# Layer 0 of the next block moved into tiles 0 and 1, and its follow-up steps placed anew, in a CIN and MLP kernel

## The chip, the cores and the metric

One core of a Trainium2 chip runs the whole program. The metric is the device time of one execution in microseconds (us). TensorE is called PE, VectorE DVE, ScalarE ACT, GpSimd POOL and SyncE SP.

## What is computed

A recommender tower. For each of 512 samples 39 rows of 16 numbers are gathered from 39 tables. Three layers of products of feature pairs follow, each summed with a filter matrix, then an MLP of three matrices. Cut to the core:

```python
e = stack([tbl_f[ids[:, f]] for f in range(39)], axis=1)      # 512 x 39 x 16
xk = e; outs = []
for W in [f0, f1, f2]:                                        # each gives 128 rows
    z = einsum('bfd,bgd->bfgd', e, xk).reshape(b, f * g, d)
    xk = einsum('bpd,pm->bmd', z, W)
    outs.append(xk)
h = concatenate([sum(concatenate(outs, 1), -1), dense_ctx], 1)
h = relu(h @ W_top1 + b_top1); h = relu(h @ W_top2 + b_top2)
y = h @ W_top3
```

## The kernel before

The 512 samples are worked in 16 blocks of 32. A block has 32 x 16 = 512 columns, and is cut into 4 tiles (t = 0 to 3) of 128 columns. The blocks form a software pipeline: while block b is in layer 1, layer 0 of block b + 1 is computed between its groups. Blocks 0, 14 and 15 are written out, blocks 1 to 13 are a loop. Block 15 has no successor, so it carries no layer 0 work.

**Layer 1** is most of the program. For each tile PE runs 10 groups (g = 0 to 9) of three matmuls: high part of x1 by high part of w1 (L791), high by low (L792), low by high (L795), into one PSUM bank. By the pattern `adaadadaad` groups 0, 2, 3, 5, 7, 8 go to ACT ("a" groups, three banks psa) and groups 1, 4, 6, 9 to DVE ("d" groups, two banks psd). A group that is done is scaled by the features x0c in four operations (three in g = 9): by ACT (L642) into `parts`, by DVE (L534) on top of what ACT has put there. A PE group waits until its bank has been read: an "a" group for the "a" group three before it, a "d" group for the "d" group two before it. After the fourth "d" group of a tile DVE sums the first half of `parts` (L505); it waits for all "a" and "d" groups of the tile. The second half is summed after the first "d" group of the next tile. Places below are written (t, g) for PE; the tables of ACT and DVE count their own groups, (t, n), so that ACT's n = 0 to 5 are g = 0, 2, 3, 5, 7, 8 and DVE's n = 0 to 3 are g = 1, 4, 6, 9.

**Layer 0** of block b + 1 is seven steps k = 0 to 6 on PE, placed by the table `L0_AT` behind a group. k = 0, 1, 6 are one fp32 matmul (L749; two records in the trace), k = 2 to 5 are three matmuls on split operands z0h and z0l (L744 to L746). `L0_END` is the step that closes the sum. Step 0 waits until all four x1l parts of block b are made, since they read the same bank ps0. `TURN_AT` places four transposes of x0. ACT makes z0h of k = 3, 4, 5 at `ZH_AT` and of k = 2, one block earlier, at `ZH_EARLY_AT` (L598); POOL makes z0l from them (L361) in a fixed order among its gathers (L345), its products z0 (L354) and x0d (L370).

**Behind layer 0** stands a chain of two engines: DVE sums ps0 (`SUM_AT`, L499), then ACT copies x1h of tile 0 (`HIGH_AT`, L613), DVE makes x1l of tile 0 (`LOW_AT`, L495), ACT x1h of tile 1, and so on; each waits for the one before. x1h and x1l of tile 3 follow in the next block, at ACT's (0, 0) and behind DVE's first group. ACT copies the x0c of the next block at `SCALARS_AT` (L621). Block 0 has tables of its own (`..._FIRST`) for all but `ZH_EARLY_AT` and `SCALARS_AT`.

Of the kernel before, what the change touches and what calls it, by code (L numbers as in the profile page):

```python
# [41 lines left out]
L0T = -(-SHIFTS // SPT)  # L42
# [15 lines left out]
assert all(p.count("a") == SLOTS and p.count("d") <= SLOTS for p in PATTERN)  # L58


L0_AT = {(0, 6): [0], (0, 8): [1], (0, 9): [2], (1, 0): [3], (1, 4): [4], (2, 2): [5], (2, 3): [6]}
L0_AT_FIRST = {(1, 6): [0], (1, 8): [1], (2, 0): [2], (2, 2): [3], (2, 4): [4], (2, 6): [5], (2, 8): [6]}
TURN_AT = (1, 1)
TURN_AT_FIRST = (1, 5)
WARMING = 3


SPLIT = [2, 3, 4, 5]
L0_END = 6
NS = len(SPLIT)  # L70
ZH_AT = {(0, 0): 3, (0, 3): 4, (1, 1): 5}
ZH_EARLY_AT = {(2, 5): 2}
assert sorted([*ZH_AT.values(), *ZH_EARLY_AT.values()]) == SPLIT


SUM_AT = (2, 0)
SUM_AT_FIRST = (3, 0)
HIGH_AT = {(2, 3): 0, (3, 1): 1, (3, 4): 2}
HIGH_AT_FIRST = {(3, 2): 0, (3, 3): 1, (3, 5): 2}
LOW_AT = {(2, 2): 0, (3, 0): 1, (3, 3): 2}  # L80
LOW_AT_FIRST = {(3, 1): 0, (3, 2): 1, (3, 3): 2}
SCALARS_AT = {(1, 0): 0, (1, 5): 1, (3, 5): 2}
PIECES = [(0, 2), (2, 4), (4, L0T)]
FIRST_PIECES = [(0, 1), (1, 3), (3, 5), (5, L0T)]
LAST = BB * (F - FPC * (CH - 1))
# [21 lines left out]
def starts(b):  # L107

    return isinstance(b, int) and b == 0


def in_halves(b):

    return not isinstance(b, int) or b >= 2


def build(nc, tables, ids, w0a, w0b, w1, w2, wt1, bt1, wt2, bt2, wt3, dense, mask, ident, out):
# [4 lines left out]
    with ExitStack() as ctx:  # L122
# [359 lines left out]
        def _(dve):  # L482
# [14 lines left out]
            def sum_cur0(b, at):  # L497
                dve.wait_ge(l0_steps, L0T * (b + 1))
                dve.tensor_reduce(s0[:, at], ps0[:, :].rearrange("p (b d) -> p b d", d=D), AX.X,  # L499
                                  ALU.add).then_inc(s0_summed, 1)  # L500
# [19 lines left out]
            def block_of(b, ahead, at=None):  # L520
                for t in range(TILES):
                    T = b * TILES + t
                    groups = [g for g in range(NG) if PATTERN[t][g] == "d"]
                    for n, g in enumerate(groups):
# [66 lines left out]
        def _(act):  # L591
            def pair_high_part(b, k):

                i = SPLIT.index(k)
                act.wait_ge(z0_ready, (b - 1) * L0T + k + 1)
                act.wait_ge(l0_steps, L0T * b)
                c = slice(COLS * i, COLS * i + COLS)
                act.activation(z0h[0:ROWS, c], pairs[0:ROWS, k, :], ACT.Copy).then_inc(z0h_ready, 1)  # L598

            def high_part(b, t):  # L600

                c = slice(128 * t, 128 * t + 128)
# [24 lines left out]

            def block_of(b, ahead, ahead2):
                for t in range(TILES):
                    T = b * TILES + t  # L630
                    groups = [g for g in range(NG) if PATTERN[t][g] == "a"]
                    for n, g in enumerate(groups):
# [95 lines left out]
        def _(pe):  # L728
            def layer0(b, k):

                if k == 0 and not starts(b):
                    pe.wait_ge(x1l_ready, b * TILES)
                if starts(b):
                    pe.wait_ge(z0_first, k + 1)
                else:
                    pe.wait_ge(z0_ready, (b - 1) * L0T + k + 1)
                if k in SPLIT and in_halves(b):

                    i = SPLIT.index(k)
                    pe.wait_ge(z0h_ready, (b - 2) * NS + i + 1)  # L740
                    pe.wait_ge(z0l_ready, (b - 2) * NS + i + 1)
                    c = slice(COLS * i, COLS * i + COLS)
                    w = slice(M * i, M * i + M)
                    pe.matmul(ps0[:, :], w0h[0:ROWS, w], z0h[0:ROWS, c], start=False, stop=False)  # L744
                    pe.matmul(ps0[:, :], w0h[0:ROWS, w], z0l[0:ROWS, c], start=False, stop=False)  # L745
                    pe.matmul(ps0[:, :], w0l[0:ROWS, w], z0h[0:ROWS, c], start=False, stop=(k == L0_END)).then_inc(l0_steps, 1)  # L746
                    return
                rows = F * len(range(SPT * k, min(SPT * k + SPT, SHIFTS)))
                pe.matmul(ps0[:, :], w0s[0:rows, k, :], pairs[0:rows, k, :], start=(k == 0), stop=(k == L0_END)).then_inc(l0_steps, 1)  # L749

# [21 lines left out]
            def block_of(b, ahead):  # L772
                for t in range(TILES):
                    T = b * TILES + t
                    d, a = D_OFF[t], A_OFF[t]
                    hi, lo = x1h[:, 128 * t:128 * t + 128], x1l[:, 128 * t:128 * t + 128]
                    pe.wait_ge(x1h_ready, T + 1)
                    for g in range(NG):
                        n = M * min(GF, F - GF * g)
                        c = slice(GF * M * g, GF * M * g + n)  # L780
                        if PATTERN[t][g] == "d":
                            y, full = psd[d % D_RING], y_d
                            if d >= D_RING or not starts(b):
                                pe.wait_ge(acc_steps, b * ND + d - D_RING + 1)
                            d += 1
                        else:
                            y, full = psa[a % A_RING], y_a
                            if a >= A_RING or not starts(b):
                                pe.wait_ge(act_prods, b * NA + a - A_RING + 1)
                            a += 1  # L790
                        pe.matmul(y[:, 0:n], hi, w1h[:, c], start=True, stop=False)  # L791
                        pe.matmul(y[:, 0:n], hi, w1l[:, c], start=False, stop=False)  # L792
                        if g == 0:
                            pe.wait_ge(x1l_ready, T + 1)
                        pe.matmul(y[:, 0:n], lo, w1h[:, c], start=False, stop=True).then_inc(full, 1)  # L795
                        if ahead:
                            l0_at = L0_AT_FIRST if starts(b) else L0_AT
                            for k in l0_at.get((t, g), []):
                                layer0(b + 1, k)
                            if (t, g) == (TURN_AT_FIRST if starts(b) else TURN_AT):  # L800
                                turn_x0(b + 1)
                        if g == NG - 1 and (t or not starts(b)):
                            grams(T - 1, (t - 1) % TILES)
# [5 lines left out]
                pe.matmul(ps0[:, :], w0s[0:ROWS, 0, :], w0s[0:ROWS, 0:4, :].rearrange("p t m -> p (t m)"), start=True, stop=True)  # L809
            pe.wait_ge(const_in, 16 * 5)  # L810
            turn_x0(0)
            for k in range(L0T):
                layer0(0, k)
            pe.wait_ge(w1h_ready, 3)
            pe.wait_ge(w1l_ready, 3)
# [2 lines left out]
            with pe.Fori(1, NBLK - 2) as b:  # L818
                block_of(b, True)
# [108 lines left out]
```

## Time and profile before

| | us |
|---|---|
| median of 3 runs | 678.79 |
| runs | 676.92 to 680.29 |
| profiled execution, its own time | 680.29 |
| its span | 678.5 |
| blocks 2 to 14, each | 35.4 to 35.5 |

The profiled execution took 680.29 us; its span runs from the first to the last instruction. The work before block 0 takes 41.0 us, block 0 takes 50.9 us, block 1 takes 36.0 us. PE is busy 94% of the span, DVE 79%, ACT 77%, POOL 63%. In the views below a merged row gives its start, its length, and in brackets how long the engine was idle before it and what released it.

### The profile page before, as it was taken

The numbers are of one execution on the slowest core, as the hardware profiler recorded it, in microseconds if no ns is written. First come the engines' busy times: TensorE is split into PE (matmuls) and PEld (weight loads), VectorE is DVE, ScalarE is ACT, GpSimd is POOL, SyncE is SP. The second block draws the span as 40 slices with busy tenths as digits, with TensorE's granted clock in tenths as the row PEclk, the third lists the DMA queues.
The fourth block names the chain that finished last, engine by engine and source line by source line (L and its number), as shares of the span: only waits on it lengthen the run. The fifth ranks groups of instructions, "written<-read, shape, count | busy, mean of one in ns | idle before, by whom it ended". The sixth has DMA issues, their size and how long they took to land.

```text
span 678.5 us, 11726 instructions
## 1 busy us (share of the span) xinstructions
PE 637.4 (94%) x2567; PEld 476.1 (70%) x2567; DVE 538.6 (79%) x1216; ACT 524.8 (77%) x1842; POOL 428.4 (63%) x416
## 2 busy tenths in 40 slices
PE   0568989999999999999999999999999999999998
PEld 0235757777777777777777777777777777775663
DVE  1435688979797979898988888898989797998870
ACT  1215597979898988898888888888979797898762
POOL 6876386868686869595959687786867542002430
PEclk9996999999999999999999999999999999999899
DMA  7550413132222222222212131313031230402000
GB/s 212 119 122 10 106 13 95 29 75 45 73 47 73 48 72 43 70 48 66 54 43 76 37 83 38 83 28 92 10 93 26 73 85 0 112 0 75 0 1 0
DMA packets 58220, 40.28 MB, mean 59 GB/s; under 512 B 36625, under 2 KB 41055, under 8 KB 58202
## 3 DMA queue, kind: packets, MB, share of 16 engines
q1 hardware_dynamic: 52376, 38.73, 22.8%
q0 software_dynamic: 5120, 1.29, 2.1%
q10 hardware_dynamic: 706, 0.06, 0.1%
q8 instruction: 6, 0.10, 0.1%
q14 instruction: 12, 0.10, 0.0%
HBM read 38.13 MB, written 1.94 MB: 59 GB/s over the span
## 4 chain that ended last, share of the span: by engine, by line
PE 84%; ACT 1%; DVE 1%; issue 1%; POOL 0%; DVEq 0%; ACTq 0%
PE psa L791 12%; PE psa L792 12%; PE psa L795 12%; PE psd L791 8%; PE psd L795 8%; PE psd L792 8%; PE ps L749 5%; PE psg L769 5%; PE ps L744 2%; PE ps L746 2%; PE ps L745 2%; PE psg L856 1%; PE psg L850 1%; PE psg L851 1%; PE psd L871 1%
## 5 line engine op out<-in xcount | busy, mean ns | idle before, releaser
L642 ACT ACTIVATE parts<-psa,x0c 128x128 f32<-128x128 f32 x1536 | 434.3, 424 | 76.3 <-PE psa L795 61.0
L534 DVE SCALAR_TENSOR_TENSOR parts<-psd,x0c,parts 128x128 f32<-128x128 f32 x960 | 265.3, 343 | 77.7 <-PE psd L795 50.3
L505 DVE TENSOR_REDUCE cur<-parts 128x64 f32<-128x1536 f32 x128 | 223.6, 1747 | 7.1 <-DVE parts L534 3.0
L791 PE MATMUL psa<-w1h,x1h 128*128 128x512 f32 x384 | 176.3, 459 | 5.0 <-ACT parts L642 4.5
L792 PE MATMUL psa<-w1l,x1h 128*128 128x512 f32 x384 | 152.4, 397 | 0.0
L795 PE MATMUL psa<-w1h,x1l 128*128 128x512 f32 x384 | 152.2, 396 | 0.0
L345 POOL DMA_INDIRECT emb<-tables,idx x130 | 126.3, 972 | 26.1 <-issue 24.4
L354 POOL TENSOR_TENSOR pairs<-x0t,pairs 117x512 f32<-117x512 f32 (+1 forms) x105 | 135.1, 1298 | 10.4 <-DMA x0t<-x_rows 9.4
L361 POOL TENSOR_TENSOR z0l<-pairs,z0h 117x512 fp32r<-117x512 f32 x56 | 72.8, 1300 | 101.5 <-ACT z0h L598 101.0
L791 PE MATMUL psd<-w1h,x1h 128*128 128x512 f32 (+1 forms) x256 | 113.1, 442 | 6.3 <-issue 4.9
L795 PE MATMUL psd<-w1h,x1l 128*128 128x512 f32 (+1 forms) x256 | 98.0, 383 | 0.0
L792 PE MATMUL psd<-w1l,x1h 128*128 128x512 f32 (+1 forms) x256 | 98.0, 383 | 0.0
L791 PEld LDWEIGHTS psa<-w1h,x1h 128*128 128x128 f32 x384 | 72.6, 189 | 30.0 <-ACT parts L642 7.5
L792 PEld LDWEIGHTS psa<-w1l,x1h 128*128 128x128 f32 x384 | 72.8, 190 | 22.1 <-issue 4.1
L795 PEld LDWEIGHTS psa<-w1h,x1l 128*128 128x128 f32 x384 | 72.6, 189 | 17.9
L370 POOL TENSOR_TENSOR x0d<-x0c,mask_sb 128x320 f32<-128x320 f32 x64 | 46.7, 730 | 49.9 <-PE psg L769 49.2
L791 PEld LDWEIGHTS psd<-w1h,x1h 128*128 128x128 f32 x256 | 48.4, 189 | 30.9 <-DVE parts L534 12.2
L792 PEld LDWEIGHTS psd<-w1l,x1h 128*128 128x128 f32 x256 | 48.6, 190 | 16.8 <-issue 7.5
L749 PE MATMUL ps<-pairs,w0s 117*128 117x512 f32 (+1 forms) x112 | 59.8, 624 | 0.3 <-issue 0.3
L795 PEld LDWEIGHTS psd<-w1h,x1l 128*128 128x128 f32 x256 | 48.5, 189 | 9.1
L769 PE MATMUL psg<-x0d,cur 128*128 128x320 f32 x128 | 45.0, 432 | 0.0
L598 ACT ACTIVATE z0h<-pairs 117x512 fp32r<-117x512 f32 x56 | 38.9, 694 | 3.4 <-POOL pairs L354 3.4
(83 smaller groups left out, 503.7 us busy)
## 6 DMA issues: line engine op xcount, KB each, us to landing
pairs<-x_rows SPq DMA_DIRECT2D x113, 156.0 KB
pairs<-x_rows SPq DMA_DIRECT2D x30, 234.0 KB
x0t<-x_rows SPq DMA_DIRECT2D x16, 234.0 KB
emb<-tables,idx POOLq DMA_INDIRECT x130
x_rows<-emb SPq DMA_DIRECT2D x13, 72.0 KB
wt_sb<-w_top SPq DMA_DIRECT2D x1, 768.0 KB, 6.0
parts<-w SPq DMA_DIRECT2D x1, 704.0 KB, 5.0
x_rows<-emb SPq DMA_DIRECT2D x13, 40.0 KB
```

Of the source, the lines that this page charges most:

```text
L345: pool.indirect_dma_start(emb[0:n, c, :], None, tables, bass.IndirectOffsetOnAxis(idx[0:n, c:c + 1], 0)).then_inc(gathered, 16)
L354: pool.tensor_tensor(pairs[0:rows, k, :], x0t[0:rows, :], pairs[0:rows, k, :], ALU.mult).then_inc(z0_ready, 1)
L361: pool.tensor_tensor(z0l[0:ROWS, c], pairs[0:ROWS, k, :], z0h[0:ROWS, c].bitcast(F32), ALU.subtract).then_inc(z0l_ready, 1)
L370: pool.tensor_tensor(x0d[:, t % 2, :, :], x0c[:, t, :].unsqueeze(1).to_broadcast([128, TB, FX]), mask_sb[:, :].unsqueeze(2).to_broadcast([ ...
L505: return dve.tensor_reduce(cur1[:, t % 2, first:end], terms[:, first:end, :, :], AX.XY, ALU.add)
L534: op = dve.scalar_tensor_tensor(acc, y[:, M * j:M * j + M], x0c[:, t, GF * g + j:GF * g + j + 1], acc, ALU.mult, ALU.add)
L642: op = act.activation(lanes(dst, j), y[:, M * j:M * j + M], ACT.Copy, scale=x0c[:, t, GF * g + j:GF * g + j + 1])
L749: pe.matmul(ps0[:, :], w0s[0:rows, k, :], pairs[0:rows, k, :], start=(k == 0), stop=(k == L0_END)).then_inc(l0_steps, 1)
L769: pe.matmul(psg[:, 0:TB * FX], cur1[:, t % 2, :], x0d[:, t % 2, :, :].rearrange("p b f -> p (b f)"), start=True, stop=True).then_inc(g2_do ...
L791: pe.matmul(y[:, 0:n], hi, w1h[:, c], start=True, stop=False)
L792: pe.matmul(y[:, 0:n], hi, w1l[:, c], start=False, stop=False)
L795: pe.matmul(y[:, 0:n], lo, w1h[:, c], start=False, stop=True).then_inc(full, 1)
```

## The change

Tables of placement are changed, and nothing else but the order in which PE takes the last two steps of layer 0. In a steady block:

| step | before | after |
|---|---|---|
| layer 0, k = 0, 1, 2 on PE | (0,6), (0,8), (0,9) | (0,5), (0,7), (0,9) |
| k = 3, 4 | (1,0), (1,4) | (1,1), (1,3) |
| k = 5, 6 | (2,2), (2,3), k = 6 last | (1,8), (1,5), k = 5 last |
| transposes | (1,1) | (0,8) |
| DVE sum of ps0, behind | first "d" group of tile 2 | third "d" group of tile 2 |
| x1h of tiles 0, 1, 2 on ACT, (t, n) | (2,3), (3,1), (3,4) | (2,4), (3,0), (3,2) |
| x1l of tiles 0, 1, 2 on DVE, (t, n) | (2,2), (3,0), (3,3) | (2,3), (3,0), (3,1) |
| x0c copies on ACT, (t, n) | (1,0), (1,5), (3,5) | (2,2), (2,3), (3,1) |
| z0h of k = 3, 4, 5 on ACT, (t, n) | (0,0), (0,3), (1,1) | (0,2), (0,4), (1,1) |
| z0h of k = 2 on ACT, (t, n) | (2,5) | (3,4) |

```diff
-L0_AT = {(0, 6): [0], (0, 8): [1], (0, 9): [2], (1, 0): [3], (1, 4): [4], (2, 2): [5], (2, 3): [6]}
+L0_AT = {(0, 5): 0, (0, 7): 1, (0, 9): 2, (1, 1): 3, (1, 3): 4, (1, 5): 6, (1, 8): 5}
...
-SUM_AT = (2, 0)
+SUM_AT, SUM_AT_FIRST = (2, 2), (3, 0)
...
             pe.wait_ge(const_in, 16 * 5)
             turn_x0(0)
-            for k in range(L0T):
+            for k in [*(k for k in range(L0T) if k != L0_END), L0_END]:
                 layer0(0, k)
```

On DVE, tiles 2 and 3 of block 14 (written out, so without the loop's register operations). L534 and L532 are the same line, the "d" groups; before:

```order
L534 SCALAR_TENSOR_TENSOR parts<-psd,x0c,parts 128x128 x4
L505 TENSOR_REDUCE cur<-parts 128x64
L499 TENSOR_REDUCE s<-ps 128x32
L534 SCALAR_TENSOR_TENSOR parts<-psd,x0c,parts 128x128 x8
L495 TENSOR_TENSOR x1l<-ps,x1h 128x128
L534 SCALAR_TENSOR_TENSOR parts<-psd,x0c,parts 128x128 x3
L505 TENSOR_REDUCE cur<-parts 128x64
L534 SCALAR_TENSOR_TENSOR parts<-psd,x0c,parts 128x128 x4
L505 TENSOR_REDUCE cur<-parts 128x64
L495 TENSOR_TENSOR x1l<-ps,x1h 128x128
```

and in the changed kernel:

```order
L532 SCALAR_TENSOR_TENSOR parts<-psd,x0c,parts 128x128 x4
L503 TENSOR_REDUCE cur<-parts 128x64
L532 SCALAR_TENSOR_TENSOR parts<-psd,x0c,parts 128x128 x8
L497 TENSOR_REDUCE s<-ps 128x32
L532 SCALAR_TENSOR_TENSOR parts<-psd,x0c,parts 128x128 x3
L493 TENSOR_TENSOR x1l<-ps,x1h 128x128
L503 TENSOR_REDUCE cur<-parts 128x64
L532 SCALAR_TENSOR_TENSOR parts<-psd,x0c,parts 128x128 x4
L503 TENSOR_REDUCE cur<-parts 128x64
L493 TENSOR_TENSOR x1l<-ps,x1h 128x128
L532 SCALAR_TENSOR_TENSOR parts<-psd,x0c,parts 128x128 x4
L493 TENSOR_TENSOR x1l<-ps,x1h 128x128
```

The sum has moved two "d" groups later, the x1l of tile 0 one, and the x1l of tile 2 two groups earlier.

On ACT, the same stretch of block 14 from the third "a" group of tile 2; L642 and L640 are the "a" groups, four operations each. Before:

```order
L642 ACTIVATE parts<-psa,x0c 128x128 x8
L613 ACTIVATE x1h<-ps 128x128
L642 ACTIVATE parts<-psa,x0c 128x128 x16
L625 ACTIVATE gram<-psg 128x40x8
L613 ACTIVATE x1h<-ps 128x128
L642 ACTIVATE parts<-psa,x0c 128x128 x12
L613 ACTIVATE x1h<-ps 128x128
```

and in the changed kernel:

```order
L640 ACTIVATE parts<-psa,x0c 128x128 x4
L619 ACTIVATE x0c<-pst 128x39
L640 ACTIVATE parts<-psa,x0c 128x128 x4
L619 ACTIVATE x0c<-pst 128x39
L640 ACTIVATE parts<-psa,x0c 128x128 x4
L611 ACTIVATE x1h<-ps 128x128
L640 ACTIVATE parts<-psa,x0c 128x128 x8
L611 ACTIVATE x1h<-ps 128x128
L640 ACTIVATE parts<-psa,x0c 128x128 x4
L623 ACTIVATE gram<-psg 128x40x8
L619 ACTIVATE x0c<-pst 128x39
```

Three x0c copies have come in, and the first x1h stands one group later, ahead of the last "a" group of tile 2.

On PE, block 14, tile 2 before, where two steps of layer 0 stand between layer 1 groups:

```order
L791 MATMUL psa<-w1h,x1h 128x512
L792 MATMUL psa<-w1l,x1h 128x512
L795 MATMUL psa<-w1h,x1l 128x512
L744 MATMUL ps<-z0h,w0h 128x512
L745 MATMUL ps<-z0l,w0h 128x512
L746 MATMUL ps<-z0h,w0l 128x512
L791 MATMUL psa<-w1h,x1h 128x512
L792 MATMUL psa<-w1l,x1h 128x512
L795 MATMUL psa<-w1h,x1l 128x512
L749 MATMUL ps<-pairs,w0s 128x512
```

In the changed kernel tiles 2 and 3 hold layer 1 groups and the gram matmuls (L769) alone.

## Rows read from the trace of the kernel before

**Rows 1.** The page: busy engines, and the granted clock in 40 slices.

```profile
PE 637.4 (94%) x2567; PEld 476.1 (70%) x2567; DVE 538.6 (79%) x1216; ACT 524.8 (77%) x1842; POOL 428.4 (63%) x416
...
PEclk9996999999999999999999999999999999999899
```

**Rows 2.** Busy time by stretch: block 7, its tiles 0, 2, 3, then tile 2 of block 15.

```profile
core 0: us, PE busy (x) PEld busy (x) DVE busy (x) ACT busy (x) POOL busy (x), PEclk, DMA share, GB/s
305.18:340.62 35.44, 35.44 (x152) 27.56 (x151) 31.00 (x75) 30.57 (x114) 26.96 (x27) 1.00 0.24 58
305.18:314.96 9.78, 9.78 (x42) 7.29 (x40) 8.49 (x23) 8.97 (x34) 8.19 (x9) 1.00 0.15 19
324.13:333.07 8.94, 8.94 (x40) 6.93 (x38) 8.21 (x20) 7.41 (x29) 8.39 (x9) 1.00 0.35 81
333.07:340.62 7.55, 7.55 (x34) 5.87 (x33) 7.43 (x19) 7.44 (x30) 7.01 (x7) 1.00 0.06 5
603.92:611.31 7.39, 7.39 (x35) 5.88 (x33) 7.30 (x19) 6.82 (x27) 0.72 (x1) 1.00 0.00 0
```

**Rows 3.** PE in order of time: end of block 7; then block 15's last group of tile 2.

```profile
338.91 0.39 PE L791 MATMUL psa<-w1h,x1h 128*128 128x512 f32 x1
339.38 0.40 PE L795 MATMUL psa<-w1h,x1l 128*128 128x512 f32 x1
339.69 0.45 PE L791 MATMUL psd<-w1h,x1h 128*128 128x384 f32 x1
339.98 0.34 PE L792 MATMUL psd<-w1l,x1h 128*128 128x384 f32 x1
...
610.46 0.36 PE L791 MATMUL psd<-w1h,x1h 128*128 128x384 f32 x1
```

**Rows 4.** DVE in order of time: tile 2 of block 15, which starts at 603.91.

```profile
604.84 1.75 DVE L505 TENSOR_REDUCE cur<-parts 128x64 f32<-128x1536 f32 x1
606.51 1.12 DVE L534 SCALAR_TENSOR_TENSOR parts<-psd,x0c,parts 128x128 f32<-128x128 f32 x4
607.55 1.74 DVE L505 TENSOR_REDUCE cur<-parts 128x64 f32<-128x1536 f32 x1
609.21 2.94 DVE L534 SCALAR_TENSOR_TENSOR parts<-psd,x0c,parts 128x128 f32<-128x128 f32 x11
612.23 1.75 DVE L505 TENSOR_REDUCE cur<-parts 128x64 f32<-128x1536 f32 x1
```

**Rows 5.** DVE in block 7: the sum in tile 2, then tile 3.

```profile
329.38 0.68 DVE L499 TENSOR_REDUCE s<-ps 128x512 f32 x1
329.98 2.19 DVE L534 SCALAR_TENSOR_TENSOR parts<-psd,x0c,parts 128x128 f32<-128x128 f32 x8
...
333.96 1.75 DVE L505 TENSOR_REDUCE cur<-parts 128x64 f32<-128x1536 f32 x1
...
338.32 0.28 DVE L495 TENSOR_TENSOR x1l<-ps,x1h 128x128 fp32r<-128x128 f32 x1
338.52 2.93 DVE L534 SCALAR_TENSOR_TENSOR parts<-psd,x0c,parts 128x128 f32<-128x128 f32 x11
```

**Rows 6.** ACT in order of time: tile 2 of block 15, then block 7's z0h and gram.

```profile
607.79 4.36 ACT L642 ACTIVATE parts<-psa,x0c 128x128 f32<-128x128 f32 x16
...
333.76 0.68 ACT L598 ACTIVATE z0h<-pairs 117x512 fp32r<-117x512 f32 x1
334.34 2.42 ACT L642 ACTIVATE parts<-psa,x0c 128x128 f32<-128x128 f32 x8
336.63 0.46 ACT L625 ACTIVATE gram<-psg 128x320 f32 x1
```

**Rows 7.** The first steps of block 7: x1l of its tile 3 on DVE, then PE.

```profile
308.86 0.28 DVE L495 TENSOR_TENSOR x1l<-ps,x1h 128x128 fp32r<-128x128 f32 x1
...
309.62 0.39 PE L791 MATMUL psd<-w1h,x1h 128*128 128x512 f32 x1
```

**Rows 8.** ACT and PE in blocks 0 and 1, with the idle time in brackets.

```profile
64.83 0.20 ACT L621 ACTIVATE x0c<-pst 128x39 f32<-128x39 f32 x1 [3.26 <-PE pst L760]
...
84.72 0.63 ACT L598 ACTIVATE z0h<-pairs 117x512 fp32r<-117x512 f32 x1 [3.44 <-POOL pairs L354]
...
86.44 0.50 PE L791 MATMUL psa<-w1h,x1h 128*128 128x512 f32 x1 [1.26 <-ACT parts L642]
...
90.95 0.44 PE L791 MATMUL psd<-w1h,x1h 128*128 128x384 f32 x1 [0.93 <-DVE parts L534]
```

**Rows 9.** Busy time by stretch: block 0's tile 3, block 1's tile 0.

```profile
81.28:91.87 10.59, 8.15 (x34) 5.73 (x33) 7.98 (x19) 6.00 (x24) 10.05 (x10) 1.00 0.37 70
91.87:102.18 10.31, 10.06 (x41) 7.21 (x40) 8.93 (x24) 9.72 (x38) 7.31 (x8) 1.00 0.09 12
```

**Rows 10.** POOL at the turn of block 7 to block 8.

```profile
337.40 1.31 POOL L361 TENSOR_TENSOR z0l<-pairs,z0h 117x512 fp32r<-117x512 f32 x1
338.87 0.92 POOL L345 DMA_INDIRECT emb<-tables,idx  x1 [0.16 <-issue]
```

More of the change, by code:

```diff
@@ L58 @@
 assert all(p.count("a") == SLOTS and p.count("d") <= SLOTS for p in PATTERN)
-L0_AT = {(0, 6): [0], (0, 8): [1], (0, 9): [2], (1, 0): [3], (1, 4): [4], (2, 2): [5], (2, 3): [6]}
-L0_AT_FIRST = {(1, 6): [0], (1, 8): [1], (2, 0): [2], (2, 2): [3], (2, 4): [4], (2, 6): [5], (2, 8): [6]}
-TURN_AT = (1, 1)
-TURN_AT_FIRST = (1, 5)
+L0_AT = {(0, 5): 0, (0, 7): 1, (0, 9): 2, (1, 1): 3, (1, 3): 4, (1, 5): 6, (1, 8): 5}
+L0_AT_FIRST = {(1, 6): 0, (1, 8): 1, (2, 0): 2, (2, 2): 3, (2, 4): 4, (2, 6): 6, (2, 8): 5}
+TURN_AT, TURN_AT_FIRST = (0, 8), (1, 5)
 WARMING = 3
 SPLIT = [2, 3, 4, 5]
-L0_END = 6
+L0_END = 5
 NS = len(SPLIT)
-ZH_AT = {(0, 0): 3, (0, 3): 4, (1, 1): 5}
-ZH_EARLY_AT = {(2, 5): 2}
+ZH_AT = {(0, 2): 3, (0, 4): 4, (1, 1): 5}
+ZH_EARLY_AT = {(3, 4): 2}
 assert sorted([*ZH_AT.values(), *ZH_EARLY_AT.values()]) == SPLIT
-SUM_AT = (2, 0)
-SUM_AT_FIRST = (3, 0)
-HIGH_AT = {(2, 3): 0, (3, 1): 1, (3, 4): 2}
+SUM_AT, SUM_AT_FIRST = (2, 2), (3, 0)
+HIGH_AT = {(2, 4): 0, (3, 0): 1, (3, 2): 2}
 HIGH_AT_FIRST = {(3, 2): 0, (3, 3): 1, (3, 5): 2}
-LOW_AT = {(2, 2): 0, (3, 0): 1, (3, 3): 2}
+LOW_AT = {(2, 3): 0, (3, 0): 1, (3, 1): 2}
 LOW_AT_FIRST = {(3, 1): 0, (3, 2): 1, (3, 3): 2}
-SCALARS_AT = {(1, 0): 0, (1, 5): 1, (3, 5): 2}
+SCALARS_AT = {(2, 2): 0, (2, 3): 1, (3, 1): 2}
 PIECES = [(0, 2), (2, 4), (4, L0T)]
@@ L797, in block_of @@
                             l0_at = L0_AT_FIRST if starts(b) else L0_AT
-                            for k in l0_at.get((t, g), []):
-                                layer0(b + 1, k)
+                            if (t, g) in l0_at:
+                                layer0(b + 1, l0_at[t, g])
                             if (t, g) == (TURN_AT_FIRST if starts(b) else TURN_AT):
```

## The prediction

> **What bounds the kernel now.** I read the page first. PE is busy 94% of the span, at full clock in nearly every slice [rows 1]. The busy time by stretch says more: in a steady block PE is busy all 35.44 us, DVE 31.00, ACT 30.57 [rows 2]. Matmuls of 512 columns follow each other every 0.235 us (338.91 to 339.38 are two steps) [rows 3]. So the steady part is bound by PE, whose matmuls the change neither adds nor removes, and a new placement can win only what PE still waits. In time order that is one place: at (3,9) the "d" group starts 0.07 us late, and its weight load, no longer hidden, makes the next step 0.29 instead of 0.18 [rows 3]. That is 0.18 us a block, 2.5 us over 14 blocks. Blocks 0 and 1 hold more: ACT idles 3.44 us for a z0 of POOL, and behind it PE idles 1.26 and 0.93 us [rows 8].
>
> The question is therefore what the other engines can carry where the cover goes. Tile 2 of block 15 carries no layer 0 work: PE needs 7.39 us, and DVE's round of two reduces and four "d" groups, run back to back, lasts from 604.84 to 612.23, also 7.39 us [rows 2, 4]. DVE has no time to spare in a bare tile. Before the change tile 2 lasts 8.94 us on PE thanks to two layer 0 steps, and DVE's extra work fits there; only tile 3 is bare [rows 2].
>
> **Tiles 2 and 3 after the change.** Both become bare. I set time 0 at the first matmul of tile 2. Unhindered, PE starts (3,9) at 7.39 + 6.55 = 13.94, as 610.46 lies 6.55 behind the tile's start of 603.91 [rows 3, 4]. It may not start before DVE has finished the "d" group of (3,4). DVE's first reduce of a tile starts at 0.89 (333.96 against 333.07) [rows 2, 5]. From there to the group of (t,4) is 609.21 - 604.84 = 4.37 [rows 4]. The extra work ahead of that group in tile 3 is the sum, 0.60 (329.38 to 329.98), and two x1l, 0.20 each (338.32 to 338.52) [rows 5]: 1.00 in all, against 0.20 before. DVE alone thus puts the group at 0.89 + 7.39 + 4.37 + 1.00 = 13.65, its end at 14.77, and PE's start 0.05 behind that (before, 338.52 + 1.12 = 339.64 and PE at 339.69) [rows 3, 5]. PE waits 14.82 - 13.94 = 0.88, plus 0.10 for the exposed weights: 0.98 a block.
>
> ACT adds to this. Its third group of tile 2 starts at 3.88 and a group takes 1.00 when nothing is waited for [rows 6]. With an x0c copy of about 0.2 behind the third and the fourth, the fifth ends its issue at 7.3. There x1h stands, and it waits for the sum, which begins at 0.89 + 4.37 + 2 x 1.04 = 7.34 and lasts 0.68. So x1h runs at 8.08, the last "a" group of the tile from 8.26 to 9.43. DVE's reduce wants to start at 0.89 + 7.39 + 0.80 = 9.08 and needs that group: it starts at 9.46, 0.38 later. The wait at (3,9) becomes **1.36 us**, against 0.18. PE loses part of it already at (3,6), where DVE's first group of tile 3 ends at 12.25 and PE wants 7.39 + 4.44 = 11.83 [rows 7]; it is the same wait, not one more.
>
> **The start of the next block.** The next block starts at 14.78 + 1.36 = 16.14. In tile 3 ACT waits once more, for x1l of tile 1 (DVE, 13.83 to 14.11), issues x1h, then two groups, the z0h that has moved to (3,4) (0.58 from 333.76 to 334.34) [rows 6], and the last group, which ends near 18.1. DVE's reduce waits for it, about 0.9 us longer than DVE itself would need. The first "d" group follows at 19.8 and x1l of tile 3 ends at 21.1. Before the change this x1l (308.86, done at 309.14) was 1.2 us ahead of step 0 at (0,6) [rows 7]. Now step 0 stands at (0,5), which ends 4.44 behind the block's start (309.62 against 305.18) [rows 7], at 20.58: PE waits **0.6 us**. Behind it tiles 0 and 1 last over 20 us on PE while DVE has 15 us of work, so both engines catch up and tile 2 starts at the same phase again.
>
> **Edits that cost nothing.** z0h of k = 3 and 4 come later and POOL waits for them; k = 3 is used at (1,1), k = 4 at (1,3), some 4 and 2 us behind the end of their z0l, and POOL is busy 27 of 35 us [rows 2]. The transposes at (0,8) come earlier than any reader. The swap of the last two steps before block 0 costs nothing, as the seventh product is long ready. If that cover were gone each would cost at most one group, 0.7 us a block.
>
> **Blocks 0, 1 and 15.** With z0h at (3,4) and the x0c copies in tile 2, ACT no longer idles 3.26 and 3.44 us [rows 8]. Tile 3 of block 0 took 10.59 us [rows 9]; with DVE's sum ahead of its (3,4) I work it out as 7.39 + 0.6 = 8.0: a gain of 2.6, and 0.35 in tile 1. Against that, x1l of tile 2 waits there for an x1h behind ACT's sixth group, so step 0 in block 1 waits 1.3 where block 1 lost 0.5 (10.31 against 9.78) [rows 2, 9]: +0.8. Block 15 inherits 0.4 of ACT's lag.
>
> **Sum**, against the profiled execution of 680.29 us: 14 x (1.36 - 0.18) = +16.5 for blocks 1 to 14; 13 x 0.6 = +7.8 for step 0 in blocks 2 to 14; -2.6 - 0.35 + 0.8 + 0.4 = -1.75. Together +22.5, or 702.8. That execution lies 1.5 us above the median of 678.79, so I state 701.5.
>
> **Rivals.**
> *DVE alone.* If ACT is quicker than I think (x1h ahead of the last group costs nothing, and the reduce behind tile 3 is not held), only 14 x (0.98 - 0.18) = 11.2 and about -2.5 are left: 687.5 against the median. For it speaks that this term needs only rows of DVE. Against it, x1h cannot run before the sum, and DVE issues the sum at 7.34. Chance 0.22.
> *Faster.* DVE's and ACT's lag is swallowed by the banks, because tile 1 ends with a layer 0 step at (1,8) and both enter tile 2 with slack. Then PE waits nowhere: -2.5 in steady blocks, -1.8 at the start, 674.5. It decides if DVE finishes (3,4) by 13.9 instead of 15.2; it would have to do its bare round in 6.8 us, and rows 4 show 7.39 with no gap. Chance 0.07.
> *No change.* A wait near 0.35 us a block, which cancels the gain at the start: 679. Chance 0.05.
> *POOL joins in.* z0l of k = 2 ran at 337.40, before the turn of the block, and the last gather behind it at 338.87 [rows 10]. Now z0h of k = 2 ends at 17.0, so both move about 5 us later against the block, and the rows of the block after next are written later. My estimate leaves this just ahead of step 1; if it is late by 1 us a block, PE waits up to 13 more: 714. Chance 0.09.
> *Clock.* Behind idle times of 1.26 and 0.93 us within 6 us the granted clock stayed at 1.00, the level of 2.4 GHz [rows 8, 9]. It fell for long once, in the fourth slice (a 6 in the page's row) [rows 1], after longer idling. By that I let the new waits of 0.6 to 1.36 us cost their own length alone. If instead they brought PE to 1.2 GHz for one tile a block, 30 matmuls would cost about 0.2 us more each: 6 us a block, 84 in all, 785. Chance 0.02. The Trainium skill (TensorE: Matmul & The Clock Gate, "A second HAM failure mode: psum-queue depth-cycling") states that frequent short idling between groups of matmuls that cycle through PSUM banks makes the clock go back and forth; by that rule this last case would hold, and the trace so far disagrees, with 1.00 in the stretch of those gaps.
>
> **How the numbers follow.** The forecast has 0.55, the rivals 0.22, 0.07, 0.05, 0.09 and 0.02. The range of 686 to 709 takes in the DVE case and the forecast with an error of a third in its two waits; it leaves out the faster and the unchanged case, the clock, and most of POOL's, near 2 in 10. A difference of 0.5% is about what a measurement can tell from none: faster 0.08, same 0.05, slower 0.87.
>
> **What would show it.** Right: a steady block of 37.4 us; PE's busy share in tiles 2 and 3 below 1; "d" groups at (3,6) and (3,9) released by DVE; DVE back to back through tiles 2 and 3 but for a wait for ACT before the reduce; step 0 (L747 there) or the group behind it late by 0.6. Blocks 0 and 1 shorter by about 2 us. Wrong: blocks of 35.3 us, tiles 2 and 3 of 7.4 each, or DVE's groups spaced under 0.26 us; or waits of PE for z0l or z0, which would be POOL's case.

## The result, and the profile after

The changed kernel takes 701.25 us (700.21 to 703.43, 4 runs) against 679.54 (676.92 to 681.72, 4 runs): a ratio of 1.0325, 95% interval 1.028 to 1.0371. It is slower. The profiled execution took 700.51 us, its span is 698.7.

Busy engines and granted clock of the changed kernel, against [rows 1], and two groups of its page:

```profile
PE 643.2 (92%) x2567; PEld 472.3 (68%) x2567; DVE 538.7 (77%) x1216; ACT 518.5 (74%) x1842; POOL 429.9 (62%) x416
...
PEclk9877999999999999999999999999999999999999
...
L503 DVE TENSOR_REDUCE cur<-parts 128x64 f32<-128x1536 f32 x128 | 223.6, 1747 | 23.7 <-ACT parts L640 18.8
...
L789 PE MATMUL psd<-w1h,x1h 128*128 128x512 f32 (+1 forms) x256 | 115.2, 450 | 12.1 <-DVE parts L532 12.1
```

The same two groups in the kernel before:

```profile
L505 DVE TENSOR_REDUCE cur<-parts 128x64 f32<-128x1536 f32 x128 | 223.6, 1747 | 7.1 <-DVE parts L534 3.0
...
L791 PE MATMUL psd<-w1h,x1h 128*128 128x512 f32 (+1 forms) x256 | 113.1, 442 | 6.3 <-issue 4.9
```

No engine has more work. PE's shown busy time is 5.8 us longer (643.2 against 637.4) for the same 2567 records, because the first matmul behind a wait is shown longer: 0.50 us at 345.30 below, where the others take 0.39 or 0.40. PE's share falls. New are PE's 12.1 us of idle time before "d" groups, released by DVE, and 18.8 us that DVE's reduces wait for ACT. Busy time by stretch of the changed kernel: block 7, its tiles 0, 2, 3, then block 0's tile 3, block 1's tile 0, block 15's tile 0, against [rows 2, 9] (columns as there):

```profile
311.82:349.12 37.30, 36.04 (x153) 27.41 (x151) 31.01 (x74) 30.11 (x114) 26.95 (x26) 1.00 0.24 55
311.82:322.72 10.90, 10.45 (x46) 7.58 (x44) 8.53 (x22) 9.84 (x36) 9.00 (x9) 1.00 0.22 40
333.06:340.43 7.37, 7.37 (x35) 5.92 (x33) 7.28 (x18) 6.07 (x24) 6.84 (x8) 1.00 0.39 90
340.43:349.12 8.69, 7.88 (x35) 5.82 (x33) 8.23 (x21) 6.98 (x29) 3.97 (x4) 1.00 0.03 3
79.43:87.42 7.99, 7.63 (x35) 5.90 (x33) 7.90 (x19) 5.69 (x23) 6.21 (x6) 1.00 0.36 83
87.42:98.91 11.49, 10.45 (x46) 7.58 (x44) 8.92 (x24) 10.23 (x38) 8.55 (x9) 1.00 0.20 37
610.24:618.32 8.08, 7.62 (x34) 5.86 (x33) 7.68 (x20) 8.08 (x33) 0.72 (x1) 1.00 0.00 0
```

A steady block takes 37.30 instead of 35.45 us. Tile 2 is bare and takes its 7.37; tile 3, just as bare, takes 8.69, so PE waits 1.32 there; tile 0 takes 10.90. The granted clock is 1.00 in each of these stretches. Where PE waits is read in its order of time (start, length, in brackets the idle time and its releaser); these are (3,6), (3,9) and step 0 of the next block:

```profile
344.63 0.39 PE L793 MATMUL psa<-w1h,x1l 128*128 128x512 f32 x1
345.30 0.50 PE L789 MATMUL psd<-w1h,x1h 128*128 128x512 f32 x1 [0.28 <-DVE parts L532]
...
348.19 0.44 PE L789 MATMUL psd<-w1h,x1h 128*128 128x384 f32 x1 [0.53 <-DVE parts L532]
...
353.33 0.40 PE L793 MATMUL psa<-w1h,x1l 128*128 128x512 f32 x1
354.18 1.12 PE L747 MATMUL ps<-pairs,w0s 117*128 117x512 f32 x2 [0.45 <-DVE x1l L493]
```

The idle time in brackets is short, because a matmul is shown for 0.39 us while the next one starts 0.235 behind it; the delay is read from the starts. From 344.63 to 345.30 are 0.67 us where 0.235 is the normal step; step 0 starts 0.85 behind its forerunner, 0.62 late.

DVE from the first "d" group of tile 2 to the first of the next block, against [rows 4, 5]:

```profile
335.59 1.12 DVE L532 SCALAR_TENSOR_TENSOR parts<-psd,x0c,parts 128x128 f32<-128x128 f32 x4
336.62 1.74 DVE L503 TENSOR_REDUCE cur<-parts 128x64 f32<-128x1536 f32 x1
338.28 2.15 DVE L532 SCALAR_TENSOR_TENSOR parts<-psd,x0c,parts 128x128 f32<-128x128 f32 x8
340.35 0.68 DVE L497 TENSOR_REDUCE s<-ps 128x512 f32 x1
340.95 0.86 DVE L532 SCALAR_TENSOR_TENSOR parts<-psd,x0c,parts 128x128 f32<-128x128 f32 x3
341.72 0.28 DVE L493 TENSOR_TENSOR x1l<-ps,x1h 128x128 fp32r<-128x128 f32 x1
342.46 1.75 DVE L503 TENSOR_REDUCE cur<-parts 128x64 f32<-128x1536 f32 x1 [0.46 <-ACT parts L640]
...
346.82 0.28 DVE L493 TENSOR_TENSOR x1l<-ps,x1h 128x128 fp32r<-128x128 f32 x1
347.02 1.12 DVE L532 SCALAR_TENSOR_TENSOR parts<-psd,x0c,parts 128x128 f32<-128x128 f32 x4
...
351.06 1.75 DVE L503 TENSOR_REDUCE cur<-parts 128x64 f32<-128x1536 f32 x1 [0.92 <-ACT parts L640]
```

The group of (3,4) ends at 347.02 + 1.12 = 348.14 and PE's (3,9) starts at 348.19. Between the groups DVE never rests but for the two reduces that wait for ACT, 0.46 and 0.92 us. What held ACT, against [rows 6]:

```profile
339.10 1.26 ACT L640 ACTIVATE parts<-psa,x0c 128x128 f32<-128x128 f32 x4
341.11 0.28 ACT L611 ACTIVATE x1h<-ps 128x128 fp32r<-128x128 f32 x1 [0.75 <-issue]
341.28 2.17 ACT L640 ACTIVATE parts<-psa,x0c 128x128 f32<-128x128 f32 x8
...
347.14 0.28 ACT L611 ACTIVATE x1h<-ps 128x128 fp32r<-128x128 f32 x1 [1.03 <-DVE x1l L493]
347.31 2.17 ACT L640 ACTIVATE parts<-psa,x0c 128x128 f32<-128x128 f32 x8
349.31 0.69 ACT L596 ACTIVATE z0h<-pairs 117x512 fp32r<-117x512 f32 x1
```

x1h stands idle until 341.11; the sum ended at 340.35 + 0.68 = 341.03. The last "a" group of tile 2 comes behind it, and DVE's reduce at 342.46 behind that.

### The profile page after: what moved, and what is told of

Read it like the earlier page. It is cut to its first block and busy times, and to the rows that moved or that the text cites. A ratio compares the mean times of both kernels' runs of the same rounds, so it can differ in the third digit from the quotient of the medians.

```text
span 698.7 us, 11739 instructions
## 1 busy us (share of the span) xinstructions
PE 643.2 (92%) x2567; PEld 472.3 (68%) x2567; DVE 538.7 (77%) x1216; ACT 518.5 (74%) x1842; POOL 429.9 (62%) x416
## 5 line engine op out<-in xcount | busy, mean ns | idle before, releaser
L640 ACT ACTIVATE parts<-psa,x0c 128x128 f32<-128x128 f32 x1536 | 440.7, 431 | 94.6 <-PE psa L793 88.2
L532 DVE SCALAR_TENSOR_TENSOR parts<-psd,x0c,parts 128x128 f32<-128x128 f32 x960 | 266.0, 342 | 80.9 <-PE psd L793 64.1
L503 DVE TENSOR_REDUCE cur<-parts 128x64 f32<-128x1536 f32 x128 | 223.6, 1747 | 23.7 <-ACT parts L640 18.8
L359 POOL TENSOR_TENSOR z0l<-pairs,z0h 117x512 fp32r<-117x512 f32 x56 | 72.7, 1298 | 122.6 <-ACT z0h L596 122.4
L789 PE MATMUL psd<-w1h,x1h 128*128 128x512 f32 (+1 forms) x256 | 115.2, 450 | 12.1 <-DVE parts L532 12.1
L747 PE MATMUL ps<-pairs,w0s 117*128 117x512 f32 (+1 forms) x112 | 61.9, 644 | 7.4 <-DVE x1l L493 6.8
L611 ACT ACTIVATE x1h<-ps 128x128 fp32r<-128x128 f32 x64 | 20.5, 320 | 47.5 <-issue 33.1
```

The costliest lines, as they stand in the source:

```text
L359: pool.tensor_tensor(z0l[0:ROWS, c], pairs[0:ROWS, k, :], z0h[0:ROWS, c].bitcast(F32), ALU.subtract).then_inc(z0l_ready, 1)
L503: return dve.tensor_reduce(cur1[:, t % 2, first:end], terms[:, first:end, :, :], AX.XY, ALU.add)
L532: op = dve.scalar_tensor_tensor(acc, y[:, M * j:M * j + M], x0c[:, t, GF * g + j:GF * g + j + 1], acc, ALU.mult, ALU.add)
L640: op = act.activation(lanes(dst, j), y[:, M * j:M * j + M], ACT.Copy, scale=x0c[:, t, GF * g + j:GF * g + j + 1])
```

## The experiments

The kernels ran in sets, each set beside the kernel before on its own chip. The ratios are to it, within the set; its median was 675.5 to 677.4 us in these sets, below the 679.54 of the result. The block and tile times come from the starts of the layer 1 groups in each profile. A bare tile takes 7.37 us, tile 0 with its layer 0 steps as changed 10.19.

**Layer 0 alone.** The tables of PE, the transposes and z0h of k = 3 to 5 as changed; the rest back:

```diff
-SUM_AT, SUM_AT_FIRST = (2, 2), (3, 0)
-HIGH_AT = {(2, 4): 0, (3, 0): 1, (3, 2): 2}
+SUM_AT, SUM_AT_FIRST = (2, 0), (3, 0)
+HIGH_AT = {(2, 3): 0, (3, 1): 1, (3, 4): 2}
...
-LOW_AT = {(2, 3): 0, (3, 0): 1, (3, 1): 2}
+LOW_AT = {(2, 2): 0, (3, 0): 1, (3, 3): 2}
```

(`SCALARS_AT` and `ZH_EARLY_AT` are as before too.)

> The layer 0 steps, the transposes and z0h of k = 3 to 5 stand as in the changed kernel; the sum, x1h, x1l, x0c and the early z0h stand as before. My theory: two bare tiles with 1.00 us of extra DVE work ahead of (3,4) cost 0.98 us at (2,9) and (3,9), and ACT adds nothing, as x1h at (2,3) is not held up by the sum. A steady block is 36.3 us, the kernel about 691. Step 0 at (0,5) doesn't wait. Rival, that the layer 0 placement does all of the harm (by POOL or by step 0): blocks of 37.3, 701. Rival, that only the new places of the chain do harm: blocks of 35.3, 679.

687.99 us, ratio 1.0151 (1.0107 to 1.0195); a block 36.23. Its tiles 0, 2 and 3:

```profile
308.37:318.56 10.19, 10.19 (x45) 7.66 (x44) 8.44 (x23) 8.90 (x33) 5.25 (x6) 1.00 0.23 42
328.90:336.82 7.92, 7.63 (x34) 5.87 (x33) 7.83 (x19) 6.90 (x28) 7.40 (x8) 1.00 0.37 83
336.82:344.61 7.79, 7.64 (x35) 5.89 (x33) 7.70 (x21) 7.35 (x29) 7.25 (x8) 1.00 0.05 4
```

The waits are 0.55 and 0.42, together 0.97, where 0.98 was expected for DVE alone, and tile 0 waits for nothing though step 0 stands at (0,5). So uncovering tiles 2 and 3 does harm by itself, and the places of the chain add the rest.

**The chain alone**, on the kernel before:

```diff
-SUM_AT = (2, 0)
+SUM_AT = (2, 2)
...
-HIGH_AT = {(2, 3): 0, (3, 1): 1, (3, 4): 2}
+HIGH_AT = {(2, 4): 0, (3, 0): 1, (3, 2): 2}
...
-LOW_AT = {(2, 2): 0, (3, 0): 1, (3, 3): 2}
+LOW_AT = {(2, 3): 0, (3, 0): 1, (3, 1): 2}
```

(with `SCALARS_AT` and `ZH_EARLY_AT` as changed.)

> The sum, x1h, x1l, x0c and the early z0h stand as in the changed kernel; layer 0 stands as before. My theory: with two layer 0 steps in tile 2 the chain's new places cost little: x1h behind the fourth "a" group and the held last group push the reduce by about 0.2 us, so a steady block is 35.7 us (35.46 before), +3 us, and block 0 and 1 gain about 3: 679 to 680 in all. Rival, that the chain's order alone is the harm: blocks near 37, 697.

683.09 us, ratio 1.0089 (1.0065 to 1.0114); a block 36.17. I missed here: half a microsecond a block more than expected. The two halves of the change cost 0.77 and 0.71 us a block by themselves, 0.36 less than the 1.84 of both together. Tile 3 is 7.79, near what I had worked out, but tile 0 is 10.26 where it was 9.78 [rows 2]; the next run shows why.

**Step 0 back at (0,6)**, on the changed kernel:

```diff
-L0_AT = {(0, 5): 0, (0, 7): 1, (0, 9): 2, (1, 1): 3, (1, 3): 4, (1, 5): 6, (1, 8): 5}
+L0_AT = {(0, 6): 0, (0, 7): 1, (0, 9): 2, (1, 1): 3, (1, 3): 4, (1, 5): 6, (1, 8): 5}
```

> The changed kernel with step 0 of layer 0 back at (0,6). My theory: x1l of tile 3 is done 4.93 us behind the block's start in the changed kernel's trace, step 0 then stands at 5.14, so its wait of 0.6 is gone: a steady block 36.7 instead of 37.3, tiles 2 and 3 unchanged at 7.37 and 8.69, the kernel about 693. Rival, that the lag only moves on to a later place of tile 0: 37.3 and 701.

696.38 us, ratio 1.0269 (1.0224 to 1.0313); a block 37.08, tile 0 10.67. Only 0.23 of the wait is gone. DVE and PE in block 7, which starts at 309.57:

```profile
313.20 1.12 DVE L532 SCALAR_TENSOR_TENSOR parts<-psd,x0c,parts 128x128 f32<-128x128 f32 x4
314.23 0.28 DVE L493 TENSOR_TENSOR x1l<-ps,x1h 128x128 fp32r<-128x128 f32 x1
```

```profile
313.78 0.40 PE L793 MATMUL psa<-w1h,x1l 128*128 128x512 f32 x1
314.38 0.50 PE L789 MATMUL psd<-w1h,x1h 128*128 128x512 f32 x1 [0.20 <-DVE parts L532]
```

With no step 0 ahead of it, the group of (0,6) itself wants to start at 314.02, and it needs the bank of (0,1), which DVE leaves at 314.32. I had let that wait be absorbed by step 0 and forgot it when I took step 0 away. It is the rival of the expectation that held, in the greater part: the lag moves on. In the chain-alone run the same holds.

**The early z0h back at (2,5)**, but for block 0:

```diff
-ZH_EARLY_AT = {(3, 4): 2}
+ZH_EARLY_AT = {(2, 5): 2}
+ZH_EARLY_AT_FIRST = {(3, 4): 2}
...
```

(The lines that read the new table are left out here, and so for the tables that are new in kernels below.)

> The changed kernel with the early z0h of k = 2 back at (2,5) in all blocks but block 0. My theory: ACT ends tile 3 about 0.58 earlier, DVE's reduce starts earlier by as much, x1l of tile 3 too, and the wait of step 0 falls from 0.6 to near 0: a steady block 36.75, tile 3 unchanged at 8.7, the kernel about 694. Rival, that step 0 is late because of DVE's own lag and not of ACT: 37.3 and 701.

691.9 us, ratio 1.0215 (1.017 to 1.026); a block 36.81, tile 3 8.70, tile 0 10.40. As expected, in the greater part: the z0h ahead of ACT's last group of tile 3 is what makes step 0 late by some 0.5; 0.2 of the 0.7 remains.

**x1h of tile 0 behind the last group of tile 2:**

```diff
-HIGH_AT = {(2, 4): 0, (3, 0): 1, (3, 2): 2}
+HIGH_AT = {(2, 5): 0, (3, 0): 1, (3, 2): 2}
```

> The changed kernel with x1h of tile 0 one "a" group later, behind the last group of tile 2. My theory: that group no longer waits for the sum, DVE's reduce at the start of tile 3 is no longer held 0.38 us, and the wait of tile 3 falls by that: tile 3 8.3 instead of 8.69, tile 0 as it was at 10.9, a block 36.9, the kernel about 5 us below the changed one. Rival, that DVE's own work sets the wait: tile 3 stays at 8.7.

691.87 us, ratio 1.0229 (1.0203 to 1.0254); a block 36.76, tile 3 8.15, tile 0 10.92. The mechanism holds, the size was off: 0.54 us came back, not 0.38. DVE shows why (tile 3 starts at 335.51):

```profile
335.44 0.68 DVE L497 TENSOR_REDUCE s<-ps 128x512 f32 x1
336.03 0.86 DVE L532 SCALAR_TENSOR_TENSOR parts<-psd,x0c,parts 128x128 f32<-128x128 f32 x3
336.81 0.28 DVE L493 TENSOR_TENSOR x1l<-ps,x1h 128x128 fp32r<-128x128 f32 x1
337.01 1.74 DVE L503 TENSOR_REDUCE cur<-parts 128x64 f32<-128x1536 f32 x1
```

From the last group to the reduce are 337.01 - 336.03 = 0.98 us with an x1l between them. Block 15 has none there and needs 0.95: its last group starts at 609.21 + 8 x 0.259 = 611.28, the reduce at 612.23 [rows 4]. An x1l at this place costs next to nothing (0.03 us): DVE's own share of the lag is 0.80, not 1.00, and ACT's is the larger by as much.

**A sixteenth of the sum:**

```diff
-                dve.tensor_reduce(s0[:, at], ps0[:, :].rearrange("p (b d) -> p b d", d=D), AX.X,
+                dve.tensor_reduce(s0[:, at], ps0[:, :].rearrange("p (b d) -> p b d", d=D)[:, :, 0:1], AX.X,
```

> The changed kernel, in which the sum of ps0 reads one of the 16 numbers of each sample only (the part of the result that comes from layer 0's sum is left out). The sum's 0.60 us on DVE shrinks to about 0.1. My theory: DVE's lag ahead of (3,4) is 0.5 smaller, and what remains of ACT's hold is near 0.37, so tile 3 falls from 8.69 to about 8.2, tile 0 stays, a block is 36.8. Rival, that DVE's work is not what PE waits for in tile 3: 8.7 and 37.3.

692.34 us, ratio 1.0232 (1.0204 to 1.0259); tile 3 8.20, tile 0 10.91, a block 36.81. The sum now takes 0.18 us, and half a microsecond less of it is half a microsecond less of wait. This run does not tell DVE's own queue from ACT's hold, though: x1h waits for the end of the sum and is earlier by the same half microsecond, and the reduce of tile 3 still waits 0.46 us for ACT, as in the changed kernel. The two are told apart by the run before this one.

**Block 0 alone**, on the kernel before:

```diff
+ZH_EARLY_AT_FIRST = {(3, 4): 2}
...
+SCALARS_AT_FIRST = {(2, 2): 0, (2, 3): 1, (3, 1): 2}
```

> The kernel before, in which block 0 alone takes the new places of the early z0h and of the x0c copies; steady blocks are untouched. My theory: tile 3 of block 0 falls from 10.6 to 8.0, the first tile of block 1 grows from 10.3 to about 11, steady blocks stay at 35.46, and the kernel is 2 us faster than before, 0.3%. Rival, that the start is set by something else: no difference in tile 3 of block 0.

673.21 us, ratio 0.9967 (0.9951 to 0.9984). Tile 3 of block 0 is 7.99, tile 0 of block 1 is 10.80, steady blocks 35.45. That part of the change is a gain, of 0.3%, which the steady blocks outweigh in the changed kernel.

**The kernel before, mended:** block 0 as above, but with the early z0h one group later and x1h of tile 2 one group earlier, and one entry changed in steady blocks:

```diff
+ZH_EARLY_AT_FIRST = {(3, 5): 2}
...
-HIGH_AT_FIRST = {(3, 2): 0, (3, 3): 1, (3, 5): 2}
-LOW_AT = {(2, 2): 0, (3, 0): 1, (3, 3): 2}
+HIGH_AT_FIRST = {(3, 2): 0, (3, 3): 1, (3, 4): 2}
+LOW_AT = {(2, 2): 0, (3, 1): 1, (3, 3): 2}
...
+SCALARS_AT_FIRST = {(2, 2): 0, (2, 3): 1, (3, 1): 2}
```

> The kernel before with block 0 mended further (early z0h behind its last "a" group, x1h of tile 2 one group earlier) and, in steady blocks, one entry changed: x1l of tile 1 is made behind DVE's second group of tile 3 and not ahead of it. My theory: DVE's 0.20 us ahead of (3,4) is gone, PE no longer waits at (3,9), tile 3 is 7.4 and a block 35.3; with block 0 and 1 this makes 4 to 5 us less than before, 0.7%. Rival, that the 0.18 us at (3,9) is not DVE's: 35.46 and 0.4%.

671.13 us, ratio 0.993 (0.991 to 0.995), faster than both kernels, by 0.7% against the kernel before. Block 7, its tile 3, block 0's tile 3 and block 1's tile 0:

```profile
297.29:332.56 35.27, 35.27 (x153) 27.59 (x151) 30.97 (x74) 30.48 (x114) 26.92 (x27) 1.00 0.26 58
325.19:332.56 7.37, 7.37 (x35) 5.92 (x33) 7.26 (x18) 7.25 (x29) 6.85 (x7) 1.00 0.04 4
77.32:85.31 7.99, 7.63 (x35) 5.90 (x33) 7.90 (x19) 5.69 (x23) 6.49 (x7) 1.00 0.35 83
85.31:95.41 10.10, 10.03 (x42) 7.21 (x40) 8.93 (x24) 10.10 (x38) 7.57 (x8) 1.00 0.15 19
```

The 0.18 us at (3,9) [rows 3] was DVE's 0.20 us for one x1l. With it behind the group of (3,4), for which PE's (3,9) waits, tile 3 is as short as a tile can be.

**Three places back at once**, on the changed kernel: step 0 at (0,6), x1h at (2,5), the early z0h at (2,5) in all blocks but block 0.

> The changed kernel with all three places that let ACT or step 0 hold something up put back at once: step 0 at (0,6), the early z0h at (2,5) but in block 0, x1h of tile 0 behind the last group of tile 2. My theory: only DVE's own lag in two bare tiles is left, tile 0 takes its bare 10.1, tile 3 about 8.2, a block is 36.0 to 36.1, the kernel about 683. Rival, that the parts are not independent and the lag shows up elsewhere: a block above 36.4.

688.03 us, ratio 1.0142 (1.0087 to 1.0198); a block 36.43. Tile 0 takes the 10.2 expected, tile 3 8.54 and not 8.2. ACT, with z0h and x1h at the same place:

```profile
335.81 0.80 ACT L597 ACTIVATE z0h<-pairs 117x512 fp32r<-117x512 f32 x1
336.33 0.44 ACT L612 ACTIVATE x1h<-ps 128x128 fp32r<-128x128 f32 x1
```

The code issues z0h first. x1h comes 0.5 later for it, x1l and the reduce of DVE wait. So I turned the two round:

```diff
-                        zh_early = ZH_EARLY_AT_FIRST if starts(b) else ZH_EARLY_AT
-                        if ahead2 and (t, n) in zh_early:
-                            pair_high_part(b + 2, zh_early[t, n])
...
                             if (t, n) in SCALARS_AT:
                                 scalars(b + 1, SCALARS_AT[t, n])
+                        zh_early = ZH_EARLY_AT_FIRST if starts(b) else ZH_EARLY_AT
+                        if ahead2 and (t, n) in zh_early:
+                            pair_high_part(b + 2, zh_early[t, n])
```

> The kernel with three places put back, with one thing more: at (2,5) ACT issues x1h of tile 0 first and the early z0h behind it, not the other way round. In the run before, x1h stood behind z0h, x1l of tile 0 waited for it, and DVE's reduce with it; tile 3 took 8.54. My theory: x1l and the reduce are 0.4 us earlier, tile 3 takes 8.15 as where x1h alone was put back, tile 0 the bare 10.2, a block is 36.05 and the kernel about 683. Rival, that tile 3 is held by something else in that combination: 8.54 and 36.43 again.

682.69 us, ratio 1.0103 (1.0082 to 1.0125); tile 3 8.15, tile 0 10.18, a block 36.04. Tile 3 in the windows view, with DVE busy in all of it and PE not:

```profile
331.86:340.00 8.14, 7.62 (x34) 5.81 (x33) 8.14 (x22) 7.33 (x30) 7.60 (x8) 1.00 0.06 4
```

Now the parts add up: a block is the mended kernel's 35.27 and DVE's own lag, 0.78.

**Both kernels once more.**

> The kernel before, unchanged, looked at once more. My theory: steady blocks of 35.46 again, but the time before block 0 and the first two tiles of block 0 (41.0, 17.9 and 10.8 us in the first profile) differ by a microsecond or more, since engines idle there without a shown releaser. Rival, that they belong to the program: within 0.3 us.

> The changed kernel, unchanged, looked at once more. My theory: steady blocks of 37.30 and tile 3 of block 0 of 7.99 again, while the time before block 0 and its first two tiles (42.4, 14.9 and 10.6 us in the first profile) differ by a microsecond or more. Rival: within 0.3 us.

677.07 us against the first execution's 680.29 for the kernel before, 701.14 against 700.51 for the changed one. Steady blocks repeat (35.44 and 37.31). Tile 3 of block 0 repeats in the changed kernel, 7.99, and not in the one before: 11.00 against 10.59. The windows view of that tile, first the kernel before repeated, against [rows 9], then the layer-0-alone kernel, whose block 0 idles there too:

```profile
78.21:89.21 11.00, 9.49 (x35) 6.84 (x33) 8.39 (x21) 6.39 (x24) 10.46 (x10) 0.84 0.39 68
```

```profile
78.17:90.21 12.04, 9.33 (x34) 6.88 (x33) 7.99 (x19) 6.00 (x24) 11.38 (x11) 0.86 0.30 61
```

The granted clock is down to 0.84 and 0.86 for the tile, so part of it ran at 1.2 GHz, where [rows 9] had 1.00 with the same idle times. In every kernel whose block 0 has the early z0h and the x0c copies in the order of the change or of the mended kernel, the tile is at 1.00.

The first tile of block 0 took 15.47 against 17.91 us in the kernel before, and 17.41 against 14.85 in the changed one: 2.5 us between executions of one and the same program, in either direction. The granted clock alone does not explain it: it was 0.85 and 0.69 in that tile of the kernel before, 0.78 and 0.75 in that of the changed one, where the shortest tile had 0.75. What lies before block 0 took 40.54 against 40.98, and 40.37 against 42.36. The stretch from block 15 to the end does repeat, 89.56 and 89.55 in the kernel before, 88.41 and 88.45 in the changed one. The windows view of the 20 us behind layer 1, where layer 2 runs with the same code in both, of the kernel before:

```profile
618.71:638.71 20.00, 19.23 (x56) 10.71 (x55) 15.65 (x19) 13.63 (x25) 6.61 (x4) 0.91 0.18 56
```

and of the changed kernel:

```profile
640.51:660.51 20.00, 19.23 (x63) 10.83 (x62) 17.06 (x21) 14.89 (x27) 7.23 (x5) 1.00 0.20 58
```

PE is busy for 19.23 in both, but does 63 matmuls at a clock of 1.00 and 56 at 0.91. That fall is worth 1.6 us: the kernel with x1h behind the last group shows it as well, with 0.91 and 90.11 us from block 15 to the end, where every other kernel with this chain took 88.4 to 88.5. Kernels with the old chain and no fall took 88.0 (layer 0 alone, and block 0 alone, whose program from block 1 on is that of the kernel before, and which does 63 matmuls at 1.00 in those 20 us). What makes the clock fall there in some kernels and not in others, the runs don't tell.

## Why the prediction was right, and where a step was off

- **The bound.** PE-bound steady blocks with 0.18 us to win: right; the mended kernel wins just that, 35.46 to 35.27.
- **Tiles 2 and 3.** A wait of 1.36 was worked out, 1.32 measured, at the places named, released by DVE. The split was off. The step that was mis-sized is "two x1l, 0.20 each": the one behind tile 2's last group costs 0.03, so DVE's lag is 0.80 and PE's wait from it 0.78 (8.15 against 7.37), not 0.98; the hold by ACT is 0.54 and not 0.38. The reduce started at 342.46, 9.40 behind the tile 2 start of 333.06, where 9.46 had been worked out, so this term came out right by luck in part: one error made DVE's share 0.20 too large and ACT's too small by nearly as much, since ACT's group sets when the reduce starts.
- **Step 0.** 0.6 worked out; it starts 0.62 late, and tile 0 is 10.90 against 10.19: 0.71. The 0.10 that the prediction added for exposed weights at (3,9) it left out here. ACT's z0h as the cause is shown by its run. Not seen was the second wait at (0,6) that stands behind the first.
- **Edits at no cost.** POOL's 122.4 us of waiting for z0h hold up nobody: the waits released by DVE, with the weight loads that they expose, are 1.32 in tile 3 and 0.71 in tile 0, and make up the whole 2.03 by which a block is longer than the mended kernel's 35.27. The profile does name a product of POOL for the weight load of step 0 (12.1 us, 13 times). The products that end there, at 353.75 and 354.98, are those of k = 4 and 5, made for later steps; step 0 itself starts at 354.18, behind the x1l that ends at 354.05. Tile 1 takes 10.34 with and without the other waits.
- **Blocks 0, 1, 15.** Tile 3 of block 0: 8.0 worked out, 7.99 measured. Tile 0 of block 1: 1.3 of wait against 11.49 - 10.19 = 1.30. Block 15: 0.4 against 8.08 - 7.61 = 0.47. The 0.35 us in tile 1 of block 0 can't be told from the spread of that stretch.
- **The sum.** Blocks 1 to 14 grew by (37.89 - 35.99) + 13 x (37.30 - 35.46) = 25.8 us, where 16.5 + 7.8 + 0.8 = 25.1 had been put. The rest of the difference of the spans, 20.2 us, is -5.6: -2.6 in tile 3 of block 0, foreseen; +1.4 before block 0 (42.36 against 40.98), -3.1 in its first tile (14.85 against 17.91) and -0.2 in its second, which is within the spread that the repeats show; and -1.15 from block 15 on (88.41 against 89.56), that is +0.47 of block 15's wait less 1.6 of the clock. A net 3 us of this was not foreseen, so the spans differ by 20.2 where the sum had 22.5; the medians of four runs each, 679.54 and 701.25, differ by 21.7, which is nearer to it. That the stated 701.5 lies within 0.3 us of the median is luck: errors of both signs, 0.7 us in the blocks and 3 us outside them, stand behind it, and the kernel before alone had medians from 675.5 to 679.5 over the sets.
- **The rivals.** DVE alone is what the last of the runs shows, with 36.04 a block; it was not the changed kernel's case. POOL did not come in. Nor did the clock in steady blocks: it is 1.00 over all of block 7, and over the whole stretch from 61 us to the end of the changed kernel, with 2.0 us of waits in each block. By the rule of the Trainium skill (TensorE: Matmul & The Clock Gate, "A second HAM failure mode: psum-queue depth-cycling") the clock would have gone back and forth with such short, regular idling behind PSUM banks; in the steady blocks this trace disagrees. But what I had put against the rule, 1.00 behind the idle times of 1.26 and 0.93 us in block 0 [rows 8, 9], was one execution: the repeat of the same kernel has 0.84 in that stretch. My reason there was weaker than I took it for, and only the steady blocks settle the case.

## What to carry to other kernels

Before side work is moved out of a stretch of the busiest engine, compare the round of the next busy engine in a bare stretch with the length of that stretch: here 7.39 and 7.39 us, so the layer 0 steps in tile 2 were not a load but the cover for 0.6 us of a sum. Steps in a chain over two engines are best placed by what stands behind them on each queue: one x1h ahead of the last "a" group instead of behind it cost 0.54 us a block, one x1l behind the group that PE waits for, instead of ahead of it, gave 0.18. When a wait is taken away, look first for the next bank or buffer that the same lag holds.

## What was not expected

An x1l of 0.28 us between DVE's last group of a tile and the reduce behind it took next to no time (0.98 against 0.95 us without it), while between a group and another group it took 0.20. The rows fit one reading: the reduce starts only when that group has landed in `parts` (the group ends at 336.03 + 0.86 = 336.89, the reduce starts at 337.01), and the x1l, which starts at 336.81, runs in that gap. No run tests this reading by itself.

The clock at the two ends of the program is not set by the change alone: 0.84 and 1.00 in one and the same stretch of block 0 for the same kernel, worth 0.4 us (11.00 against 10.59), and 0.91 or 1.00 in layer 2 by kernel, worth 1.6 us, though no instruction differs there. Together with the first tile of block 0 (14.85 to 17.91 us over these two kernels, with engines idle behind no shown releaser) that makes it unsafe to read differences under some 3 us from the spans of two profiles, as the kernel before itself had spans of 678.5 and 675.2; steady blocks repeat within 0.05 us, and most within 0.02.
